# Variance of the first graph's first layer from two ScalarE squares instead of VectorE batch statistics, in a four-layer graph kernel

## The chip, the cores and the metric

The kernel runs on 8 cores of one Trainium2 chip. The batch holds 16 graphs; each core computes two of them, graph 0 and graph 1 of that core, and no core talks to another. The time of an execution is device microseconds (us) of the slowest core. A profile shows one execution: the engines are TensorE (PE, its weight loads PEld), VectorE (DVE), ScalarE (ACT), GpSimd (POOL) and the DMA queues that SyncE (SP) and GpSimd issue to.

## The reference, cut to what matters

```python
def _layernorm(x, eps=1e-5):
    m = jnp.mean(x, axis=-1, keepdims=True)
    v = jnp.var(x, axis=-1, keepdims=True)
    return (x - m) / jnp.sqrt(v + eps)

def _L0_gnn_ref(x, adj, theta, W_h, W_t, b_t):        # layer 0; layer 2 has the same form
    norm = ((jnp.sum(jnp.abs(adj), axis=-1) + 1e-06) ** (-0.5))[..., None]
    f_hom = jnp.einsum('bnm,bmd->bnd', adj, (x @ theta) * norm) * norm
    gate = jax.nn.sigmoid(x @ W_t + b_t)
    return jax.nn.elu(gate * f_hom + (1.0 - gate) * (x @ W_h))

x = _layernorm(x + _L0_gnn_ref(x, adj, ...))          # gated layer 0
x = _layernorm(x + _L1_gnn_ref(x, adj, ...))          # layer 1: three products with adj in a row
x = _layernorm(x + _L2_gnn_ref(x, adj, ...))          # gated layer 2
x = _layernorm(x + _L3_gnn_ref(x, adj, ...))          # layer 3: adj @ (x @ W) + bias
```

x is 16 x 1024 x 256, adj 16 x 1024 x 1024, all in fp32. With y = x + elu(out), the layernorm of a row of 256 needs its mean and its variance; elu(v) is computed as max(v, 0) + exp(min(v, 0)) - 1.

## The kernel before

A graph's 1024 rows are 8 tiles (t = 0 to 7) of 128 partitions by 256; two tiles are a pair (u = 0 to 3). The work is a list of eight steps, layer by layer and graph by graph: step 0 is layer 0 of graph 0, step 1 is layer 0 of graph 1, step 2 is layer 1 of graph 0, and so on. A step first takes the turned x through the weights ("through weights", lines 479 to 520), then multiplies with the adjacency (`product`, lines 544 to 579). Each matmul operand is split in a high and a low fp32r part: ScalarE writes the high part (`f_hi` L847, `xt_hi` L713), VectorE the remainder (`f_lo` L1072, `xt_lo` L1008). Every engine has its own instruction list, in an order written out by hand; engines wait for each other through counting semaphores.

While graph 0 goes through step 0, graph 1's adjacency is still arriving. Its rows come in tiles through five staging buffers (`stage_adj`, issued by SP at L408, at most five ahead). For each of them ScalarE sums the absolute values (`degrees`, L751) and VectorE ORs the bits into a flag (`mask`, L969 and L975); both must be done before SP may load the next row tile into that buffer. For graph 1 row tiles 0, 1 and 2 are looked at in step 0's products at t = 5, 6, 7 and row tiles 3 to 7 in step 1's pass through the weights at t = 0 to 4 (`LOOKS`, lines 71 to 74). The transposed adjacency of graph 1 comes in two loads of 2 MB, issued by GpSimd at L1261, the second one behind `find_norms(1, 1)`.

The part that the change touches is the end of a gated step, per pair u:
- VectorE mixes the products with the gates (L1107, L1111), ScalarE computes the exponential (L813, L815), and VectorE's `residual` writes y by two instructions of 128x512 (L1136: max(mixed, 0) + x; L1140: exp - 1 added).
- `residual` then takes two batch statistics of 128x256 (L1154, L1155) and two aggregates (L1159), which give mean and variance in `mean_var`.
- GpSimd's `inverse_deviation` makes 1/sqrt(var + eps) and -mean times that (L1294 to L1300), and ScalarE's `normalise` writes the normalised x (L822, two of 128x256).

For step 0, `residual` of pairs 0 and 1 stands in step 0's own products at t = 3 and t = 5, that of pairs 2 and 3 in step 1's products ahead of t = 0 and t = 2. Behind them on VectorE come the reads of step 1's products (L1107) and the remainders `xt_lo` of the turned x for step 2 (from t = 3). On ScalarE, `normalise` of pair 0 stands at t = 7 of step 0's products, of pair 1 at t = 2 of step 1's pass through the weights, of pairs 2 and 3 at t = 1 and t = 4 of step 1's products. In ScalarE's list for step 0's products, at t = 7: row tile 2 of graph 1, `normalise` of pair 0, `exponential` of pair 2; then the split of a weight (L828), then step 1's pass through the weights with row tile 3.

Of the kernel before, what the change touches and what calls it, by code (L numbers as in the profile page):

```python
# [14 lines left out]
ALU = mybir.AluOpType  # L15
ACT = mybir.ActivationFunctionType
# [3 lines left out]
P = 128  # L20
# [104 lines left out]
class Signal:  # L125
# [4 lines left out]

    def at(self, step, n):

        return sum(self.counts.get(layer, 0) for layer, _ in ORDER[:step.place]) + n


def gnn_stack(nc, x, adj_rows, adj_t, weights, small, out):
# [9 lines left out]
    with ExitStack() as ctx:  # L146
# [42 lines left out]
        odd_graph = sb("odd_graph", [1, SLOTS], I32)  # L189
        stats = sb("stats", [P, 2, 6])  # L190
        mean_var = sb("mean_var", [P, T, 2])
        rstd = sb("rstd", [P, T])
        shift = sb("shift", [P, T])

# [91 lines left out]
        dve_last = signal("dve_last", every(T))  # L286
        dve_act = signal("dve_act", {0: PAIRS, 1: PAIRS, 2: PAIRS})
        dve_y = signal("dve_y", {0: PAIRS, 1: PAIRS, 2: PAIRS})
        dve_stats = signal("dve_stats", every(PAIRS))
        dve_mean = signal("dve_mean", every(PAIRS))  # L290

        pool_shifted = signal("pool_shifted", {0: PAIRS})
        pool_norm = signal("pool_norm", {0: PAIRS})
# [415 lines left out]
        def _(act):  # L709
# [105 lines left out]
                nc.scalar.activation(expo[:, u % 2], expo[:, u % 2], ACT.Exp, scale=-1.0).then_inc(act_exp.sem, 1)  # L815


            def normalise(step, u):

                for t in (2 * u, 2 * u + 1):  # L820
                    act.wait_ge(pool_shift.sem, pool_shift.at(step, u + 1))
                    last = nc.scalar.activation(xs[step.slot][:, t, :], y_buffer(step, u)[:, t % 2, :], ACT.Identity,  # L822
                                                scale=rstd[:, t:t + 1], bias=shift[:, t:t + 1])
                last.then_inc(act_x.sem, 1)
# [37 lines left out]
            for step in FRONT:  # L862
                before = step.before()
                for t in range(T):
                    for tile in looked_at(step, False, t):
                        degrees(*tile)
                    if step.layer == 0 and t == MARK_BEFORE[step.slot]:
                        mark(step)
                    act.wait_ge(pe_x.sem, pe_x.at(step, t + 1))
                    if step.gated:  # L870
                        if before is not None and t % 2 == 0:
                            side_free(step, t)
                        nc.scalar.activation(side[:, t, :], x_bank(step, t)[:, D:2 * D], ACT.Copy)
                    high_part(step, t)
                    if step.place == 0 and t == TURNED_FIRST - 1:
                        for u in range(TURNED_FIRST, PAIRS):
                            turned(step, u)
                    if step.gated and t >= 1:
                        tanh(step, t - 1)
                    if step.gated and step.layer and t in (2, 4, 6):  # L880
                        shares(step, t // 2 - 1)
                    if before is not None:
                        if before.gated and t == (1 if step.gated else 5):
                            exponential(before, PAIRS - 1)
                        if step.gated and t in normalise_places(step):
                            normalise(before, 1 + normalise_places(step).index(t))
                if step.gated:
                    tanh(step, T - 1)
                    for u in range(PAIRS - 1 if step.layer else 0, PAIRS):
                        shares(step, u)  # L890
                if step.layer == 0:
                    end_sums(step)
                if before is not None and not step.gated:
                    normalise(before, 1)
                    if step.layer == LAST:
                        normalise(before, 2)
                for stage in range(step.last_stage + 1):
                    for t in range(T):
                        for tile in looked_at(step, True, t):
                            degrees(*tile)  # L900
                        if step.place == 1 and t in (1, 4):
                            normalise(before, 2 + t // 4)
                        if before is not None and not step.gated and stage == 0:
                            if step.layer == CHAIN and t in (2, 4):
                                normalise(before, 1 + t // 2)
                            if step.layer == LAST and t == 1:
                                normalise(before, 3)
                        if stage < step.last_stage:
                            act.wait_ge(pe_product.sem, pe_product.at(step, stage * T + t + 1))
                            nc.scalar.activation(f_hi[:, f_buffer(step, stage + 1), t, :], product_bank(step, stage, t),  # L910
                                                 ACT.Copy, scale=norms[:, step.slot, INV_SUM, t:t + 1]
                                                 ).then_inc(act_f_hi.sem, 1)
                        else:
                            if t == (5 if step.layer == LAST else 7):
                                normalise(step, 0)
                            if 3 <= t < 3 + PAIRS:
                                if step.after().layer == LAST:
                                    part(FINAL[0], t - 3)
                                else:
                                    turned(step.after(), t - 3)  # L920
                            if step.gated and t in (3, 5, 7):
                                exponential(step, t // 2 - 1)
                    if step.place == 0:

                        act.wait_ge(load_second, 16)
                        split_weights(range(FIRST, EARLY))
                    if step.place == LATE_SPLIT and stage == 0:

                        act.wait_ge(load_late, 16)
                        act.wait_ge(pe_logit.sem, pe_logit.at(STEPS[1], T))  # L930
                        split_weights(range(EARLY, MATRICES))
# [27 lines left out]
        def _(dve):  # L959
# [155 lines left out]
            def statistics_free(step, u):  # L1115
                if u:
                    dve.wait_ge(dve_mean.sem, dve_mean.at(step, u))
                elif step.before():
                    dve.wait_ge(dve_mean.sem, dve_mean.at(step.before(), PAIRS))


# [6 lines left out]
            def residual(step, u):  # L1128
# [4 lines left out]
                if step.gated:  # L1133
# [3 lines left out]
                                                   ALU.add).then_inc(dve_act.sem, 1)  # L1137
                    dve.wait_ge(dve_act.sem, dve_act.at(step, u + 1))
                    dve.wait_ge(act_exp.sem, act_exp.at(step, u + 1))
                    nc.vector.scalar_tensor_tensor(to, expo[:, u % 2], -1.0, to, ALU.add,  # L1140
                                                   ALU.add).then_inc(dve_y.sem, 1)
                elif step.layer == CHAIN:
# [103 lines left out]
        def _(pool):  # L1246
# [41 lines left out]


            def inverse_deviation(step, u):  # L1290
                pool.wait_ge(dve_mean.sem, dve_mean.at(step, u + 1))
                pool.sem_inc(waits_apart, 1)
                at = rstd[:, 2 * u:2 * u + 2]
# [155 lines left out]
```

## Time and profile before

| | us |
|---|---|
| median of 3 runs (all: 316.93, 328.55, 317.74) | 317.74 |
| the profiled execution | 316.99 |
| its span on the slowest core (core 6) | 315.2 |
| spans of cores 0 to 7 | 315.1, 313.8, 313.3, 313.6, 313.9, 312.6, 315.2, 312.9 |
| busy on core 6: PE, DVE, ACT, POOL | 292.4, 216.0, 168.1, 122.9 |

A span runs from the first to the last instruction of a core; the execution's time lies 1.8 us over the longest of them. Busy shares are means over stages with different limits: on core 6 DMA moves data nearly without a break until about 71 us, and from then on hardly any until the end.

### The profile page before, as it was taken

To read this page: it belongs to the slowest core of one execution; us is meant where nothing else is said; L and a number is where in the kernel's file an instruction comes from. 1 tells how busy PE (TensorE), PEld (TensorE's weight loads), DVE (VectorE), ACT (ScalarE), POOL (GpSimd) and SP (SyncE) were. 2 spreads that over 40 slices of the span, in tenths; PEclk is the share of its full clock that TensorE was granted. 3 is DMA by queue.
4 is the path that set the end of the run, shared out by engine and by line. 5 is a ranking of instruction groups with operands and counts; after the bars stand their busy time and mean duration, and the time that the engine had idled before them with its cause. 6 is when DMAs were issued, how large, how long until landed. Compare 5 with 4: busy or idle time off the path is not lost.

```text
span 315.2 us, 5781 instructions; the slowest of 8 cores (312.6 to 315.2 us)
## 1 busy us (share of the span) xinstructions
PE 292.4 (93%) x2120; PEld 274.7 (87%) x2120; DVE 216.0 (69%) x475; ACT 168.1 (53%) x360; POOL 122.9 (39%) x213
## 2 busy tenths in 40 slices
PE   2599998899989899999999999999999999999990
PEld 1488897779989899999999999989998999788990
DVE  0698389778997774368764437684797659984483
ACT  2699648996756242124531202498368864644341
POOL 0163624327648400015840001434143322877653
PEclk9999999999999999999999999999999999999997
DMA  7999999991000000000000000000000000000042
GB/s 141 363 332 336 285 266 338 316 305 42 2 1 2 0 2 0 2 0 3 0 2 0 2 0 2 0 2 2 2 1 0 2 0 2 1 0 2 0 168 104
DMA packets 6846, 23.87 MB, mean 76 GB/s; under 512 B 672, under 2 KB 1056, under 8 KB 6560
## 3 DMA queue, kind: packets, MB, share of 16 engines
q1 hardware_dynamic: 4608, 15.08, 15.5%
q0 software_dynamic: 2208, 8.39, 8.4%
q8 instruction: 19, 0.31, 0.4%
q14 instruction: 11, 0.09, 0.1%
HBM read 21.37 MB, written 2.10 MB: 74 GB/s over the span
## 4 chain that ended last, share of the span: by engine, by line
PE 59%; DMA 15%; DVE 12%; ACT 4%; issue 4%; POOL 3%; SPq 2%; DVEq 0%; POOLq 0%; ACTq 0%
PE product_ps L571 33%; DMA stage_adj<-in_adj_rows 11%; PE product_ps L621 9%; PE x_ps L504 6%; DMA adj<-in_adj_t 4%; PE product_ps L504 2%; PE logit_ps L518 2%; PE product_ps L518 2%; PE turn_ps L461 2%; DVE y L1140 2%; DVE mixed L1107 2%; PE x_ps L657 1%; DVE y L1136 1%; ACT f_hi L751 1%; DVE f_lo L1072 1%
## 5 line engine op out<-in xcount | busy, mean ns | idle before, releaser
L571 PE MATMUL product_ps<-f_hi,adj 128*128 128x256 f32 x640 | 158.0, 287 | 2.1 <-DVE side L1086 1.1
L571 PE MATMUL product_ps<-f_lo,adj 128*128 128x256 f32 x640 | 155.1, 283 | 0.0
L571 PEld LDWEIGHTS product_ps<-f_hi,adj 128*128 128x128 f32 x640 | 122.6, 192 | 4.1 <-DVE side L1086 1.5
L571 PEld LDWEIGHTS product_ps<-f_lo,adj 128*128 128x128 f32 x640 | 122.7, 192 | 0.0
L1294 POOL TENSOR_SCALAR rstd<-mean_var 128x2 f32<-128x2 f32 x31 | 8.0, 259 | 125.5 <-DVE mean_var L1159 124.8
L822 ACT ACTIVATE x<-y,shift,rstd 128x256 f32<-128x256 f32 x62 | 33.8, 593 | 38.6 <-POOL shift L1300 38.6
L713 ACT ACTIVATE xt_hi<-turn_ps 128x512 fp32r<-128x512 f32 x24 | 14.0, 593 | 43.2 <-PE turn_ps L461 43.2
L1072 DVE SCALAR_TENSOR_TENSOR f_lo<-product_ps,norms,f_hi 128x256 fp32r<-128x256 f32 x40 | 19.2, 480 | 25.5 <-ACT f_hi L910 25.1
L910 ACT ACTIVATE f_hi<-product_ps,norms 128x256 fp32r<-128x256 f32 x32 | 14.5, 472 | 34.9 <-PE product_ps L571 34.9
L1086 DVE SCALAR_TENSOR_TENSOR side<-product_ps,norms,side 128x256 f32<-128x256 f32 x48 | 22.6, 474 | 9.7 <-PE product_ps L571 9.7
L504 PE MATMUL x_ps<-w_hi,xt_hi 128*128 128x512 f32 (+1 forms) x64 | 24.3, 379 | 4.1 <-DVE w_lo L1165 3.3
L621 PE MATMUL product_ps<-adj,f_hi 128*128 128x512 f32 (+1 forms) x80 | 26.6, 348 | 0.2 <-DVE f_lo L1014 0.2
L621 PE MATMUL product_ps<-adj,f_lo 128*128 128x512 f32 (+1 forms) x80 | 26.4, 347 | 0.0
L1298 POOL TENSOR_TENSOR rstd<-rstd,minus_half 128x2 f32<-128x2 f32 x31 | 23.4, 754 | 2.6
L504 PE MATMUL x_ps<-w_lo,xt_hi 128*128 128x512 f32 (+1 forms) x64 | 23.9, 374 | 0.0
L504 PE MATMUL x_ps<-w_hi,xt_lo 128*128 128x512 f32 (+1 forms) x64 | 23.8, 371 | 0.0
L1008 DVE TENSOR_TENSOR xt_lo<-turn_ps,xt_hi 128x512 fp32r<-128x512 f32 x24 | 16.3, 684 | 8.6 <-ACT xt_hi L713 8.6
L1107 DVE SCALAR_TENSOR_TENSOR mixed<-product_ps,norms,gate 128x256 f32<-128x256 f32 x32 | 14.8, 475 | 10.3 <-PE product_ps L571 10.3
L461 PE MATMUL turn_ps<-identity,x 128*128 128x128 f32 x96 | 15.0, 285 | 6.2 <-DMA x<-in_x 6.1
L1287 POOL TENSOR_TENSOR side<-side,stage_adj 128x512 f32<-128x512 f32 x12 | 16.0, 1336 | 10.1 <-ACT gate L804 10.1
L751 ACT ACTIVATE f_hi<-stage_adj 128x1024 fp32r<-128x1024 f32 x16 | 17.1, 1067 | 4.9 <-DMA stage_adj<-in_adj_rows 4.9
L1072 DVE SCALAR_TENSOR_TENSOR f_lo<-x_ps,norms,f_hi 128x256 fp32r<-128x256 f32 x24 | 11.6, 482 | 10.7 <-ACT f_hi L847 10.4
(144 smaller groups left out, 607.1 us busy)
## 6 DMA issues: line engine op xcount, KB each, us to landing
stage_adj<-in_adj_rows SPq DMA_DIRECT2D x16, 512.0 KB, 10.8
adj<-in_adj_t POOLq DMA_DIRECT2D x8, 512.0 KB, 10.7
adj<-in_adj_t POOLq DMA_DIRECT2D x2, 2048.0 KB, 15.6
x<-in_x SPq DMA_DIRECT2D x4, 512.0 KB, 7.2
stage_adj<-in_weights SPq DMA_DIRECT2D x1, 1024.0 KB, 7.3
out<-x SPq DMA_DIRECT2D x1, 1024.0 KB, 3.9
out<-x SPq DMA_DIRECT2D x3, 256.0 KB, 3.1
gate<-in_weights SPq DMA_DIRECT2D x1, 512.0 KB, 8.1
```

What stands on the lines that cost most here:

```text
L461: last = nc.tensor.transpose(turn_ps[u % 2][:, k, t * P:(t + 1) * P], xs[s][:, 2 * u + t, k * P:(k + 1) * P], identity[:, :])
L504: last = nc.tensor.matmul(x_bank(step, t)[:, 0:width * D], x_part[:, k, tile], w_part[:, k, first:first + width, :], start=n == 0, stop=n ...
L571: last = nc.tensor.matmul(product_bank(step, stage, t), block, f, start=(m == 0 and part is f_hi), stop=(m == T - 1 and part is f_lo))
L621: last = nc.tensor.matmul(unit_bank(step, i)[:, at:at + width], f, block, start=(m == 0 and part is f_hi), stop=(m == T - 1 and part is f_lo))
L751: nc.scalar.activation(unread, stage_adj[:, r, :].rearrange("p (t d) -> p t d", d=D), ACT.Abs, accum_out=sums[:, step.slot, 0, m:m + 1]).t ...
L822: last = nc.scalar.activation(xs[step.slot][:, t, :], y_buffer(step, u)[:, t % 2, :], ACT.Identity, scale=rstd[:, t:t + 1], bias=shift[:, ...
L1008: nc.vector.tensor_tensor(xt_lo[:, :, at], turn_ps[u % 2][:, :, :], xt_hi[:, :, at].bitcast(F32), ALU.subtract).then_inc(dve_xt.sem, 1)
L1072: nc.vector.scalar_tensor_tensor(f_lo[:, b, t, :], source, scale, f_hi[:, b, t, :].bitcast(F32), ALU.mult, ALU.subtract).then_inc(dve_f.se ...
L1086: nc.vector.scalar_tensor_tensor(side[:, t, :], source, norms[:, s, CONV + stage + 1, t:t + 1], side[:, t, :], ALU.mult, ALU.add).then_inc ...
L1107: nc.vector.scalar_tensor_tensor(mixed[:, u % 2, t % 2, :], source, norm_of(step, t), gate[:, t, :], ALU.mult, ALU.mult).then_inc(dve_last ...
L1287: nc.gpsimd.tensor_tensor(pair(side, u), pair(side, u), rest(step, u), ALU.mult).then_inc(pool_gate.sem, 1)
L1298: nc.gpsimd.tensor_tensor(at, at, minus_half[:, 0:2], ALU.pow).then_inc(pool_rstd.sem, 1)
```

## The change

For step 0 alone (graph 0, layer 0), the second instruction of y is given out in two instructions of 128x256 with an accumulated sum each (`y_sums`), and VectorE returns: no batch statistics and no aggregates. ScalarE has a new function `spread` per pair: it waits for y, makes minus the mean by a Copy of 128x2, waits for it, and runs two Squares of 128x256 with minus the mean as bias and an accumulated sum each (`squares`); their outputs go into the used-up `expo`. `spread` of pair 0 stands at t = 4 of step 0's products, ahead of `turned` (L713) of that t; of pair 1 at t = 7 behind `exponential`; of pair 2 at t = 0 of step 1's products; of pair 3 at t = 3 there, ahead of `turned` and `exponential`. GpSimd waits for the squares, scales them and adds eps in one instruction, takes the power and the product, three instructions in a chain instead of four.

```diff
+            def spread(step, u):
+                act.wait_ge(dve_y.sem, dve_y.at(step, u + 1))
+                nc.scalar.activation(minus_mean[:, 2 * u:2 * u + 2], y_sums[:, 2 * u:2 * u + 2], ACT.Copy,
+                                     scale=-1.0 / D).then_inc(act_minus_mean.sem, 1)
+                act.wait_ge(act_minus_mean.sem, act_minus_mean.at(step, u + 1))
+                for t in (2 * u, 2 * u + 1):
+                    last = nc.scalar.activation(expo[:, u % 2, t % 2, :], y_buffer(step, u)[:, t % 2, :], ACT.Square,
+                                                bias=minus_mean[:, t:t + 1], accum_out=squares[:, t:t + 1])
+                last.then_inc(act_squares.sem, 1)
...
                         for tile in looked_at(step, True, t):
                             degrees(*tile)
+                        if step.place == 1 and t == 0:
+                            spread(before, 2)
+                        if step.place == 1 and t == 3:
+                            spread(before, 3)
+                        if step.place == 0 and t == 4:
+                            spread(step, 0)
                         if step.place == 1 and t in (1, 4):
                             normalise(before, 2 + t // 4)
...
                             if step.gated and t in (3, 5, 7):
                                 exponential(step, t // 2 - 1)
+                            if step.place == 0 and t == 7:
+                                spread(step, 1)
...
                     dve.wait_ge(act_exp.sem, act_exp.at(step, u + 1))
+                    if step.place == 0:
+                        for t in (2 * u, 2 * u + 1):
+                            last = nc.vector.scalar_tensor_tensor(to[:, t % 2, :], expo[:, u % 2, t % 2, :], -1.0,
+                                                                  to[:, t % 2, :], ALU.add, ALU.add,
+                                                                  accum_out=y_sums[:, t:t + 1])
+                        last.then_inc(dve_y.sem, 1)
+                        return
                     nc.vector.scalar_tensor_tensor(to, expo[:, u % 2], -1.0, to, ALU.add,
                                                    ALU.add).then_inc(dve_y.sem, 1)
...
             def inverse_deviation(step, u):
+                if step.place == 0:
+                    pool.wait_ge(act_squares.sem, act_squares.at(step, u + 1))
+                    pool.sem_inc(waits_apart, 1)
+                    at = rstd[:, 2 * u:2 * u + 2]
+                    nc.gpsimd.tensor_scalar(at, squares[:, 2 * u:2 * u + 2], 1.0 / D, LN_EPS, ALU.mult,
+                                            ALU.add).then_inc(pool_var.sem, 1)
+                    pool.wait_ge(pool_var.sem, pool_var.at(step, u + 1))
+                    nc.gpsimd.tensor_tensor(at, at, minus_half[:, 0:2], ALU.pow).then_inc(pool_rstd.sem, 1)
+                    pool.wait_ge(pool_rstd.sem, pool_rstd.at(step, u + 1))
+                    nc.gpsimd.tensor_tensor(shift[:, 2 * u:2 * u + 2], minus_mean[:, 2 * u:2 * u + 2], at,
+                                            ALU.mult).then_inc(pool_shift.sem, 1)
+                    return
```

The rest of the diff declares the three small tiles and the two semaphores and adapts the counts, since step 0 no longer signals statistics.

## Rows read from the trace of the kernel before

**Rows 1.** Span and granted clock of the two slowest cores.

```profile
core 0: 315.1 us, clock 0.994
...
core 6: 315.2 us, clock 0.995
```

**Rows 2.** Chain that ended last, core 6: start us, us, what.

```profile
71.02 0.50 PE product_ps L571 x2
...
76.43 0.89 DVE mixed L1107 x2
...
92.92 1.66 PE x_ps L504 x12
```

**Rows 3.** Windows of ACT, core 6: stretch, length, busy (count), PEclk, DMA share, GB/s.

```profile
60.47:71.00 10.53, 10.53 (x28) 1.00 0.93 301
```

**Rows 4.** Timeline of ACT, core 0: start, us, line, what, count [idle before, releaser].

```profile
45.09 1.06 ACT L751 ACTIVATE f_hi<-stage_adj 128x1024 fp32r<-128x1024 f32 x1 [1.60 <-DMA stage_adj<-in_adj_rows]
...
51.68 1.06 ACT L751 ACTIVATE f_hi<-stage_adj 128x1024 fp32r<-128x1024 f32 x1 [2.25 <-DMA stage_adj<-in_adj_rows]
52.65 0.18 ACT L751 ACTIVATION_READ_ACCUMULATOR f_hi<-stage_adj 128x1 f32 x1
52.74 1.07 ACT L822 ACTIVATE x<-y,shift,rstd 128x256 f32<-128x256 f32 x2
...
60.27 1.05 ACT L751 ACTIVATE f_hi<-stage_adj 128x1024 fp32r<-128x1024 f32 x1
```

**Rows 5.** Timeline of ACT, core 6, 57 to 63 us.

```profile
57.00 1.06 ACT L751 ACTIVATE f_hi<-stage_adj 128x1024 fp32r<-128x1024 f32 x1 [0.24 <-DMA stage_adj<-in_adj_rows]
...
58.68 0.41 ACT L798 ACTIVATE gate<-gate 128x256 f32<-128x256 f32 x1
58.99 0.63 ACT L813 ACTIVATE expo<-mixed 128x512 f32<-128x512 f32 x1
...
60.47 1.06 ACT L751 ACTIVATE f_hi<-stage_adj 128x1024 fp32r<-128x1024 f32 x1 [0.18 <-DMA stage_adj<-in_adj_rows]
```

**Rows 6.** Groups of ACT by form, core 6: busy us, mean ns.

```profile
L792 ACT ACTIVATE sums<-sums 128x8 f32<-128x8 f32 x2 | 0.5, 232 | 0.0
```

**Rows 7.** Timeline of ACT, core 1.

```profile
57.44 0.42 ACT L798 ACTIVATE gate<-gate 128x256 f32<-128x256 f32 x1 [0.89 <-DVE gate L1065]
```

**Rows 8.** Timeline of DVE, core 6: pair 3's end, then two halves in a row.

```profile
78.67 0.69 DVE L1140 SCALAR_TENSOR_TENSOR y<-expo,y 128x512 f32<-128x512 f32 x1
79.40 0.43 DVE L1154 BATCH_NORM_STATS2 stats<-y 128x6 f32<-128x256 f32 x1
...
80.46 0.85 DVE L1107 SCALAR_TENSOR_TENSOR mixed<-product_ps,norms,gate 128x256 f32<-128x256 f32 x2
...
81.95 0.69 DVE L1008 TENSOR_TENSOR xt_lo<-turn_ps,xt_hi 128x512 fp32r<-128x512 f32 x1
...
85.06 0.46 DVE L1107 SCALAR_TENSOR_TENSOR mixed<-product_ps,norms,gate 128x256 f32<-128x256 f32 x1
85.44 0.68 DVE L1008 TENSOR_TENSOR xt_lo<-turn_ps,xt_hi 128x512 fp32r<-128x512 f32 x1
```

**Rows 9.** Timeline of ACT, core 6, 80 to 83 us.

```profile
80.51 0.57 ACT L713 ACTIVATE xt_hi<-turn_ps 128x512 fp32r<-128x512 f32 x1
80.99 0.62 ACT L813 ACTIVATE expo<-mixed 128x512 f32<-128x512 f32 x1
81.64 0.63 ACT L815 ACTIVATE expo<-expo 128x512 f32<-128x512 f32 x1
```

**Rows 10.** Timeline of PE, core 6: its idle time in 86 to 93 us.

```profile
91.76 0.38 PE L504 MATMUL product_ps<-w_hi,xt_hi 128*128 128x256 f32 x1 [0.80 <-DVE mixed L1107]
...
92.92 0.36 PE L504 MATMUL x_ps<-w_hi,xt_hi 128*128 128x256 f32 x1 [0.18 <-DVE f_lo L1072]
```

**Rows 11.** Line L1261, GpSimd's loads of graph 1's transposed adjacency, core 6.

```profile
L1261 POOL DMA_DIRECT2D adj<-in_adj_t x2: 858/860/862, 41.9 to 57.3; - x2
...
DMA to landing us min/median/max: 12.8/15.6/18.4
```

**Rows 12.** Line L852, ScalarE's only table load, core 6: duration ns min/median/max.

```profile
L852 ACT ACT_TABLE_LOAD  x1: 1283/1283/1283, 0.7 to 0.7; - x1
```

More of the change, by code:

```diff
@@ L131, in at @@
     def at(self, step, n):
-        return sum(self.counts.get(layer, 0) for layer, _ in ORDER[:step.place]) + n
+        return sum(self.counts.get(place, self.counts.get(place[0], 0)) for place in ORDER[:step.place]) + n
 def gnn_stack(nc, x, adj_rows, adj_t, weights, small, out):
@@ L191, in gnn_stack @@
         mean_var = sb("mean_var", [P, T, 2])
+        y_sums = sb("y_sums", [P, T])
+        minus_mean = sb("minus_mean", [P, T])
+        squares = sb("squares", [P, T])
         rstd = sb("rstd", [P, T])
@@ L288, in gnn_stack @@
         dve_y = signal("dve_y", {0: PAIRS, 1: PAIRS, 2: PAIRS})
-        dve_stats = signal("dve_stats", every(PAIRS))
-        dve_mean = signal("dve_mean", every(PAIRS))
+        dve_stats = signal("dve_stats", {(0, 1): PAIRS, 1: PAIRS, 2: PAIRS, LAST: PAIRS})
+        dve_mean = signal("dve_mean", {(0, 1): PAIRS, 1: PAIRS, 2: PAIRS, LAST: PAIRS})
+        act_minus_mean = signal("act_minus_mean", {(0, 0): PAIRS})
+        act_squares = signal("act_squares", {(0, 0): PAIRS})
         pool_shifted = signal("pool_shifted", {0: PAIRS})
@@ L1117, in statistics_free @@
                     dve.wait_ge(dve_mean.sem, dve_mean.at(step, u))
-                elif step.before():
+                elif step.place > 1:
                     dve.wait_ge(dve_mean.sem, dve_mean.at(step.before(), PAIRS))
```

## The prediction, made before the changed kernel was run

> **What bounds the kernel now.** I read four views in this order. First the spans of the cores: cores 0 and 6 end together [rows 1] and the other six over 1 us earlier (the table above), so two cores set the time. Then the chain that ended last on core 6. The reader is to see that up to 71.02 it runs over DMA, ScalarE and VectorE, that step 1's product starts on TensorE there, and that between 76.43 and 92.92 the chain leaves TensorE once more and runs on VectorE only [rows 2]. Then the windows and the timelines of ScalarE. From 60.47 to 71.00 ScalarE is busy for all of it [rows 3]: row sums, high parts, tanh. It is not the data that is late in that stretch but ScalarE itself. Before it, core 0 waits 2.25 us for graph 1's row tile 2 and from 51.68 on never again [rows 4]; core 6 has two small waits for rows left, 0.24 and 0.18 us [rows 5]. Last, the timeline of TensorE: in the VectorE stretch it stands idle for 0.80 and 0.18 us because VectorE reads the products late [rows 10].
>
> So the change moves work from an engine that is late after 76 us onto one that is late before 71 us. Two places decide.
>
> **The price of one `spread` on ScalarE.** The Copy of 128x2 has its nearest row in the 128x8 Copy, 0.23 us [rows 6]; the Squares wait until it has ended. A Square of 128x256 with one per-partition operand has no row. The tanh of that size with none takes 0.31 us until the next starts (58.68 to 58.99) [rows 5]; the normalisation with two takes 1.07 for a pair, 0.54 each [rows 4]. I take the middle, 0.43. Reading the accumulator costs 0.09 until the next instruction starts (52.65 to 52.74), at most its whole 0.18 [rows 4]. Sum: 0.23 + 2 x (0.43 + 0.09) = 1.27, and a little for the wait on its own semaphore: 1.3 us. Bounds: 0.23 + 2 x (0.31 + 0.09) = 1.0 and 0.23 + 2 x (0.54 + 0.18) = 1.7.
>
> **The price on VectorE.** Removed per pair: two statistics and two aggregates, from 79.40 to 80.46, 1.06 us [rows 8]. Added: the 128x512 instruction, 0.73 from its start to what follows it (78.67 to 79.40), becomes two of 128x256. One of that size and kind takes 0.38 until the next starts (85.06 to 85.44) [rows 8]. VectorE's accumulator read has no row; I take ScalarE's 0.09, with bounds of nothing and 0.18 [rows 4]. That is 2 x 0.47 = 0.94 instead of 0.73. Net gain 1.06 - 0.21 = 0.85 us per pair (1.03 to 0.67 by the bounds), with four pairs in the step.
>
> **Pair 0** (t = 4 of step 0). ScalarE waits here for y and then for its own Copy, and behind it stand `turned` of pair 1, whose high part TensorE and VectorE need, and row tile 0. On core 0 ScalarE was idle for 1.60 us here, waiting for that row at 45.09 [rows 4], room for one `spread` of 1.3 but not for a late y as well; so I put the delay of row tile 0 at 0 to 0.4 us. What it can delay further is SP's refill of that staging buffer, with row tile 5; but ScalarE comes to tile 5 later in any case (next part), so this stays hidden. Cost: nothing. If the cover were gone, it would be the 0.4.
>
> **Pair 1** (t = 7 of step 0). Here nothing covers it. `spread` comes behind the wait for row tile 2, not ahead of it, so the 2.25 us of idle time on core 0 can't hold it. On core 0 everything behind, row tiles 3 to 7, the tanhs and the last high part, moves by 1.3 us up to TensorE's start of the product. On core 6 the waits of 0.24 and 0.18 are eaten up first [rows 5]: 1.3 - 0.42 = 0.88. VectorE's earlier finish doesn't help on these two cores, as ScalarE waits for nothing of it there. GpSimd's `find_norms` behind ScalarE, and with it the second load of the transposed adjacency, move likewise: issued at 57.3 and landed 12.8 later, at 70.1 [rows 11], it comes at about 71.4, while the product, itself later, wants its first tile only after four tiles of the leading blocks. Not late.
>
> **Pair 2** (t = 0 of step 1's product). ScalarE is free then, until `normalise` needs GpSimd; VectorE, free sooner, waits for TensorE's first product. Neither counts: 0.
>
> **Pair 3** (ahead of t = 2 on VectorE, t = 3 on ScalarE). VectorE is on the chain. Its reads come at 79.61 instead of 80.46, a gain of 0.85. But on ScalarE `spread` stands ahead of `turned`: y ready at 79.6, plus 1.3 makes 80.9, so `xt_hi` starts there instead of 80.51 and ends 0.57 later, at about 81.5 [rows 9]. VectorE's `xt_lo`, at 81.95 before [rows 8], could come at 81.1 and waits until 81.5: 0.4 of the gain is left. The exponential behind it (80.99 to 82.27 [rows 9]) moves 0.4 as well, to 82.7, and VectorE wants it at about 82.8. So the chain into 92.92 is 0.4 shorter relative to TensorE's start, and TensorE's idle 0.98 there falls to about 0.6 [rows 10]. What is late next is ScalarE's `turned`, ahead of it `spread`.
>
> GpSimd has one instruction less per pair and one wait more, behind squares that come about 1.3 us after y, where the statistics took 1.06: no row tells of anyone waiting on that difference at pairs 0 to 2; for pair 3 it is bounded by 0.4 us either way.
>
> **Sum.** Core 0: 315.1 + 1.3 - 0.4 = 316.0. Core 6: 315.2 + 0.9 - 0.4 = 315.7. Core 0 becomes the slowest, 316.0; the profiled execution, 316.99, lay 1.8 over its longest span of 315.2, which makes 317.8. The median of the runs shown, 317.74, is 0.75 over the profiled execution; I keep to the execution's own count and leave that 0.75 to the range. A measurement of this kernel can tell about 2%, 6.3 us, from no change, so my forecast is no change that it can tell.
>
> **Rivals.**
> 1. *VectorE's relief counts in full and ScalarE's work is covered.* On core 1 ScalarE waits 0.89 us for VectorE's gate at 57.44 [rows 7], which VectorE's earlier finish would remove and `spread` would fill; were the slow cores like it, pair 1 would cost 0.4 only, and if `turned` at pair 3 weren't late, 0.85 would come back: 316.99 + 0.4 - 0.85 = 316.5, and 316.1 if all is covered. Against it: the two cores that set the time show no such wait. Chance 0.2.
> 2. *VectorE's new instructions run at half their rate.* Both operands and the output are fp32 in SBUF, and the sums ride on it. 256 elements more cost 0.69 - 0.46 = 0.23 us [rows 8], so a pair would take 0.46 longer, y of pair 3 is ready at 80.1, `xt_hi` ends at 82.0, and the 0.4 of gain at pair 3 is gone: core 0 at 316.4, time 318.2. Nothing here accumulates on VectorE, so no row speaks for or against. Chance 0.17. (The Trainium skill, Vector Engine (DVE) Microarchitecture Reference, Points that are easy to get wrong, has this as a rule: this instruction's shape with two sources in SBUF that are not bf16 halves its throughput, no read port being left for the accumulator. L1140 without a sum has such sources and runs at 0.69 us for 512, in line with 0.46 for 256 from PSUM [rows 8], so the trace shows no halving for the sources alone.)
> 3. *Slower: Square needs a table load of its own.* ScalarE loads its table once, 1.28 us [rows 12], for all that it computes now. If Square weren't in that set, each `spread` would be framed by two loads, 2.57 us. At pair 1 and at pair 3 these lie on the path (at pair 0 and 2 the row wait and the wait for GpSimd take most): 317.8 + 2 x 2.57 = 322.9. It decides from the first Square on, and the 2% begin at 323.3, within reach if pair 0 counts too. Chance 0.04. (The Trainium skill, ScalarE: Activation LUTs, Table sets: the hidden batching unit, says that each set has one expensive anchor and that cheap functions stand in every set as filler; its Precision budgets put square with relu, identity and abs, and Relu, Abs, Identity and Exp run here behind a single load [rows 12]. That speaks against this rival.)
>
> **How the numbers follow.** My forecast has 0.55, the rivals 0.2, 0.17 and 0.04, and 0.04 is left for what I don't see. The range: at the bottom rival 1 at 316.1, less 0.1; at the top the dear end of `spread` (0.4 more before 71 us, and the same again at pair 3, which leaves no gain there: 318.6) and the 0.75 of the median: 319.4. It leaves out little more than rival 3. Faster by over 2% (under 310.6) no case gives, 0.01; slower by over 2% only half of rival 3, 0.02; within 2% 0.97.
>
> **What would show it.** In the changed kernel's profile: a `spread` of 1.0 to 1.7 us behind the exponential of pair 2 on ScalarE; ScalarE packed from there to the product's start on the slowest core, and that start about 1 us later than 71.02 on a core like 0 or 6; VectorE going from y to the reads of the products without statistics, then waiting for `xt_hi` at step 1's t = 3; TensorE's idle time near 92 us reduced but not gone; VectorE's half instructions at about 0.47 each; one table load. I am wrong if the product starts no later, if VectorE's relief shows in full (idle time near 92 us gone), or if a second table load appears.

## The result, and the profile after

The changed kernel took 319.45 us (median of five runs), the kernel before 317.18 in the same comparison (median of five). The ratio is 1.0064, with an interval of 1.0039 to 1.009: no change at the level of 2%, but slower by 1.2 to 2.9 us. (One execution of each five, 328.55 before and 342.75 after, was some per cent slower than the rest, and the ratios here are formed without such executions, so they differ a little from the quotients of the medians.) The forecast was 317.8, and the median lies 0.05 us above the end of the range. The profiled execution took 319.49; its slowest core is core 4.

Spans of three cores after; [rows 1] answer to them. Cores 0 and 6, the slowest before, are not the slowest now:

```profile
core 0: 315.7 us, clock 0.994
...
core 4: 317.7 us, clock 0.995
...
core 6: 313.9 us, clock 0.995
```

A span shows too little here, since the cores come to the stretch in question up to 1.6 us apart before and 4.2 after. So I set four marks and compare the stretches between them, on the same core. A: ScalarE's `xt_hi` at t = 3 of step 0's products, its first piece of work after a long wait. B: the small matmul of the row flags, which TensorE runs in the first tile of step 1's product. C: the matmul of `x_ps` that waits for VectorE's `f_lo` (the second row of [rows 10]). D: the matmul that waits for VectorE's `side` in step 2's product. Timelines of ACT and PE, core 4, before:

```profile
41.70 0.60 ACT L713 ACTIVATE xt_hi<-turn_ps 128x512 fp32r<-128x512 f32 x1 [4.17 <-PE turn_ps L461]
...
70.13 0.19 PE L469 MATMUL turn_ps<-marks,ones 128*1 128x1 f32 x2
...
91.60 0.36 PE L504 MATMUL x_ps<-w_hi,xt_hi 128*128 128x256 f32 x1 [0.17 <-DVE f_lo L1072]
...
105.23 0.39 PE L571 MATMUL product_ps<-f_hi,adj 128*128 128x256 f32 x1 [0.80 <-DVE side L1086]
```

The same on core 4 after, with the rows of TensorE that had to wait in between:

```profile
43.37 0.60 ACT L718 ACTIVATE xt_hi<-turn_ps 128x512 fp32r<-128x512 f32 x1 [4.89 <-PE turn_ps L466]
...
72.89 0.19 PE L474 MATMUL turn_ps<-marks,ones 128*1 128x1 f32 x2
...
88.11 0.63 PE L466 MATMUL turn_ps<-identity,x 128*128 128x128 f32 x4 [0.47 <-DVE xt_lo L1032]
...
93.61 0.38 PE L509 MATMUL product_ps<-w_hi,xt_hi 128*128 128x256 f32 x1 [0.80 <-DVE mixed L1131]
...
94.77 0.36 PE L509 MATMUL x_ps<-w_hi,xt_hi 128*128 128x256 f32 x1 [0.18 <-DVE f_lo L1096]
...
100.02 0.38 PE L576 MATMUL product_ps<-f_hi,adj 128*128 128x256 f32 x1 [0.24 <-DVE f_lo L1096]
...
109.17 0.39 PE L576 MATMUL product_ps<-f_hi,adj 128*128 128x256 f32 x1 [1.21 <-DVE side L1110]
```

The reader is to subtract: A to B went from 28.43 to 29.52 us, B to C from 21.47 to 21.88, C to D from 13.63 to 14.40. From D to the end it is 208.67 before and 208.53 after, so on this core nothing behind D counts. Up to TensorE's last matmul that holds on all cores: D to its start is 201.22 to 201.28 before and 201.13 to 201.23 after. Only what follows that matmul varies from core to core; cores 1 and 7 end 0.8 and 1.2 us later behind D than before. The other cores give the same three stretches:

| stretch | before | after |
|---|---|---|
| A to B | 28.42 to 28.46 on five cores, 28.93 on core 3, 30.69 and 30.66 on cores 0 and 6 | 29.49 to 29.52 on all |
| B to C | 21.45 to 21.47 | 21.87 to 21.88 |
| C to D | 13.63 to 13.66 | 14.36 to 14.40 on six, 13.78 and 13.77 on cores 0 and 2 |

So there are three losses: about 1.08 us before the product starts (on cores whose row tiles came in time), 0.41 on the way to C, and 0.74 between C and D. Their sum is 2.2, about what the medians show. The span of the slowest core in these two executions is put together otherwise: core 4 after ends 2.5 us above core 6 before, of which 2.6 is that it came to A later, and from A to B it was 1.1 quicker than core 6, which had late row tiles. When a core comes to A differs in both directions (39.13 to 43.37 us after, 40.12 to 41.70 before), and A lies ahead of the first changed instruction; so the argument rests on the stretches. TensorE's idle time at 0.80 and 0.18 us [rows 10] is all still there at 93.61 and 94.77, and a wait of 0.47 at 88.11 stands before it: what the forecast wanted to see shortened by 0.4 got longer by 0.4.

### The profile page after: what moved, and what is told of

The parts are those of the page before. It is cut to its first block, busy times and chain, and to the rows that moved or that the text cites. A ratio compares the mean times of both kernels' runs of the same rounds, so it can differ in the third digit from the quotient of the medians.

```text
span 317.7 us, 5785 instructions; the slowest of 8 cores (313.9 to 317.7 us)
## 1 busy us (share of the span) xinstructions
PE 294.6 (93%) x2120; PEld 275.3 (87%) x2120; DVE 213.6 (67%) x471; ACT 172.4 (54%) x380; POOL 122.1 (38%) x209
## 4 chain that ended last, share of the span: by engine, by line
PE 56%; DVE 13%; ACT 11%; DMA 9%; issue 4%; POOL 4%; SPq 2%; DVEq 0%; ACTq 0%; POOLq 0%
PE product_ps L576 31%; PE product_ps L626 9%; PE x_ps L509 6%; DMA adj<-in_adj_t 4%; DMA stage_adj<-in_adj_rows 4%; ACT f_hi L756 3%; DVE y L1160 2%; PE product_ps L509 2%; PE product_ps L523 2%; PE logit_ps L523 2%; PE turn_ps L466 2%; DVE y L1171 2%; PE x_ps L662 1%; DVE mixed L1131 1%; ACT x L838 1%
## 5 line engine op out<-in xcount | busy, mean ns | idle before, releaser
L1337 POOL TENSOR_SCALAR rstd<-mean_var 128x2 f32<-128x2 f32 x27 | 6.4, 237 | 123.2 <-DVE mean_var L1190 122.7
L1341 POOL TENSOR_TENSOR rstd<-rstd,minus_half 128x2 f32<-128x2 f32 x27 | 19.3, 715 | 2.3
```

Source lines behind the costliest of these rows:

```text
L1341: nc.gpsimd.tensor_tensor(at, at, minus_half[:, 0:2], ALU.pow).then_inc(pool_rstd.sem, 1)
```

## The experiments

My theory began with two separate causes: `spread` of pairs 0 and 1 on a packed ScalarE (A to B), and `spread` of pair 3 standing ahead of a high part that VectorE waits for (B to C), with the loss from C to D as a consequence of the second. After the first four runs a third cause took the place of that consequence: a short pause of VectorE whose place depends on the place in its instruction list. The rival for it was that VectorE and GpSimd only meet out of step because everything is 0.4 us late. Of the runs, the first four shared one chip and the second four another; each was compared with the kernel before on its own chip (medians 319.49 and 319.57). "Rows in time" are the cores whose stretch A to B no late row tile lengthens.

| run | ratio and interval | A to B, rows in time | B to C | C to D |
|---|---|---|---|---|
| e1_late_pairs | 1.0004 (0.9981 to 1.0026) | 28.43 | 21.87 | 13.64 |
| e2_early_pairs | 1.0014 (0.9992 to 1.0035) | 29.50 | 21.46 | 13.64 |
| e3_reorder | 1.0057 (1.0034 to 1.0081) | 29.5 | 21.76, on two cores 22.01 and 22.02 | 14.37 |
| e4_spread1_early | 1.0038 (1.0008 to 1.0068) | 29.90 | 21.87 | 14.38 |
| e5_pad6 | one execution, 319.65 us | 29.5 | 21.87 | 13.63 |
| e6_pad12 | one execution, 319.4 us | 29.5 | 21.87 | 13.64 |
| e7_reorder2 | 1.0006 (0.9988 to 1.0024) | 29.5 | 20.75 | 14.37 |
| e8_late_reorder2 | 0.9976 (0.996 to 0.9991) | 28.45 | 20.75 | 13.64 |

**Pairs 2 and 3 alone, and pairs 0 and 1 alone.** The other two pairs keep their batch statistics.

```diff
+def by_squares(step, u):
+    return step.place == 0 and u in NEW        # (2, 3) in the first run, (0, 1) in the second
...
-                    if step.place == 0:
+                    if by_squares(step, u):
```

> Pairs 0 and 1 of step 0 keep the batch statistics on VectorE, pairs 2 and 3 are made by the two squares. Theory (two separate losses): the spread of pair 1 is 1.2 us of uncovered ScalarE work before step 1's product, the spread of pair 3 makes the turned high part late, and VectorE falls out of step with GpSimd afterwards. Then the stretch from row tile 2's row sum to the marks matmul is back at 19.6 to 20.6 us (changed kernel 20.8), marks to the VectorE-bound x_ps matmul stays at 21.9 (before 21.5), and the time is about 1.002 to 1.004 of before. Rival (the loss is all in the late pairs): ratio 1.006 as in the changed kernel. Rival (only the arrival of rows differed by chance): ratio 1.000 and marks to the end 243.8 as before.

> The other half: pairs 0 and 1 by two squares, pairs 2 and 3 with batch statistics. Theory (two separate losses): row tile 2's row sum to marks at about 20.8 us, marks to the x_ps matmul back at 21.5, the stretch behind it at 13.6, ratio 1.002 to 1.004. Rival (all of the loss is at the late pairs): ratio 1.000. Rival (all of it is before the product): ratio 1.006 with marks to the end 243.8.

Without `spread` of pairs 0 and 1 the stretch A to B is back at 28.43 where the row tiles came in time; without that of pairs 2 and 3 the stretch B to C is back at 21.46. So the first two losses belong to these pairs and are independent. C to D is 13.64 in both. With either half alone that third loss is gone; in the first run B to C is as late as in the change, so being late there does not bring it.

Both ratios came out below the 1.002 to 1.004 that I had expected. In time e1 shows 0.1 us of its 0.41 and e2 0.45 of its 1.08, but the intervals reach up to 0.8 and 1.1 us, so the times alone decide neither. On this chip too some cores have late row tiles: in e1, whose lists up to B are the old ones, the mean over the eight cores from A to B is 29.25, in e2 29.73, a difference of 0.48. The reading is that a late row tile covers a part of `spread`, as the forecast had it for pair 0, and that the whole 1.08 is lost where none is late; with one profiled execution of each this is argued and not shown.

**ScalarE's order in step 1's product.** The exponential of step 1's pair 0 goes ahead of `normalise` of pair 2, and `spread` of pair 3 behind `turned`.

```diff
-                        if step.place == 1 and t == 3:
-                            spread(before, 3)
+                        if step.place == 1 and t == 1:
+                            act.wait_ge(act_squares.sem, act_squares.at(before, 3))
+                            exponential(step, 0)
...
+                            if step.place == 1 and t == 3:
+                                spread(before, 3)
```

> All four pairs by two squares, but on ScalarE in step 1's product the exponential of its pair 0 comes ahead of the normalisation of pair 2 (in the 2.3 us that ScalarE waits for GpSimd there), and the spread of pair 3 comes behind the turned high part of t = 3. Theory (the late high part eats VectorE's gain): VectorE's wait of 1.06 us for the high part goes, marks to the x_ps matmul falls from 21.9 to 21.2 to 21.5, the time falls by 0.4 to 0.7 us against the changed kernel, ratio about 1.004. Rival (GpSimd's chain behind the squares is what is late, not the order on ScalarE): marks to x_ps stays at 21.9 as the normalisation of pair 3 comes later still.

On six cores B to C came down by 0.12 only, on cores 2 and 7 it got 0.14 longer, and I had expected 0.4 to 0.7. The time, 1.0057, is not distinct from that of the change. VectorE's first wait for `xt_hi` was gone, but one of the same kind came back at the next. Timelines of DVE and ACT, core 1 of that run:

```profile
84.45 1.09 ACT L838 ACTIVATE x<-y,shift,rstd 128x256 f32<-128x256 f32 x2 [1.78 <-POOL shift L1334]
...
85.45 1.06 ACT L718 ACTIVATE xt_hi<-turn_ps 128x512 fp32r<-128x512 f32 x2
...
86.06 0.69 DVE L1035 TENSOR_TENSOR xt_lo<-turn_ps,xt_hi 128x512 fp32r<-128x512 f32 x1 [0.92 <-ACT xt_hi L718]
```

ScalarE stands for 1.78 us waiting for GpSimd's shift of pair 3, whose squares now come later, and the next high part stands behind `normalise` of pair 3. The same pattern one pair on: an instruction that waits for GpSimd is in front of one that VectorE waits for. So the rival was right in its step, `normalise` of pair 3 comes later still; that the order decides is what the next run tests.

**The same, with `normalise` of pair 3 one tile later.**

```diff
-                        if step.place == 1 and t in (1, 4):
+                        if step.place == 1 and t in (1, 5):
                             normalise(before, 2 + t // 4)
```

> All four pairs by squares with the order of the reordered kernel on ScalarE, and the normalisation of pair 3 one place later, at t = 5, behind the turned high part of t = 4. Theory (a ScalarE list in which a wait for GpSimd stands ahead of a turned high part eats VectorE's gain): VectorE's second wait, 0.92 us, goes too, and marks to the x_ps matmul falls from 21.8 to 20.9 to 21.1 us, below the 21.5 of before. Rival (TensorE's turn of pair 3 then comes late and takes the time back): 21.5 or more.

B to C falls to 20.75, 1.13 less than after and 0.72 less than before: with the order out of the way, VectorE's relief reaches TensorE. Could the order alone give this, without the squares? Before, VectorE shows no wait between its first reads of step 1's products and C on any core, so high parts that came sooner could not have started its work sooner; no run has the new order alone. On core 5 the idle time there is 0.32 and 0.17 us, against 0.80 and 0.18 [rows 10]; the timeline of PE:

```profile
92.35 0.39 PE L509 MATMUL product_ps<-w_hi,xt_hi 128*128 128x256 f32 x1 [0.32 <-DVE mixed L1134]
...
93.50 0.35 PE L509 MATMUL x_ps<-w_hi,xt_hi 128*128 128x256 f32 x1 [0.17 <-DVE f_lo L1099]
```

**`spread` of pair 1 ahead of row tile 2.** Where that row is late, the squares could run in ScalarE's wait for it.

```diff
                     for t in range(T):
+                        if step.place == 0 and t == 7:
+                            spread(step, 1)
                         for tile in looked_at(step, True, t):
...
-                            if step.place == 0 and t == 7:
-                                spread(step, 1)
```

> All four pairs by two squares, but the spread of pair 1 stands at t = 7 ahead of row tile 2's row sum instead of behind the exponential of pair 2. Theory (its price is that nothing covers it): on cores that wait for row tile 2 (0.9 to 2.3 us in the kernel before) it falls into that wait, so row tile 2's row sum to marks is 19.6 to 20 us there, and the slowest core gains up to 1.2 us, ratio 1.002 to 1.004; on cores whose row tile 2 is early nothing changes. Rival (ScalarE's time there is not on the path): ratio 1.006 as in the changed kernel.

A to B became longer, 29.90, on the cores whose rows came in time: on core 2 ScalarE comes to `spread` before y of pair 1 is there, and waits 0.26 us for it. I had expected no change on such cores. The case that the run was made for, a core that waits for row tile 2, does not occur in its profiled execution. Against after no gain shows in the time either (its ratio's interval overlaps that of the change).

**Six and twelve short instructions more on VectorE.** Each only increments a semaphore; they stand ahead of step 0's work, where VectorE is idle.

```diff
+                if step.place == 0:
+                    for _ in range(6):
+                        dve.sem_inc(waits_apart, 1)
```

> The changed kernel with six semaphore increments more in VectorE's list, put where it is idle ahead of step 0's reads of the products; they cost nothing there and shift every later VectorE instruction by six places. Theory (the 0.21 us gap between two aggregates at about 99 us goes by an instruction's place in the list, and VectorE then meets GpSimd out of step): the gap moves away from that place and the stretch from the x_ps matmul to the last VectorE-bound product goes from 14.4 back to 13.6 us. Rival (the gap and the 0.7 us come from VectorE and GpSimd being 0.4 us later there): both stay, 14.4 us.

> The same with twelve increments. Theory of the place in the list: again no gap at that aggregate, 13.6 us, unless another gap falls into the same stretch; rival: 14.4 us.

C to D is back at 13.63 and 13.64, on all eight cores (13.66 at most), while B to C stays at 21.87, or longer on one core. So the rival falls: being 0.4 us late does not make VectorE and GpSimd collide worse. What moved is a pause of VectorE that waits for nothing the profile shows. Timeline of DVE after, core 4, with the two instructions of step 2 that come behind it:

```profile
99.05 0.18 DVE L1190 BATCH_NORM_AGGREGATE mean_var<-stats 128x2 f32<-128x6 f32 x1
99.44 0.18 DVE L1190 BATCH_NORM_AGGREGATE mean_var<-stats 128x2 f32<-128x6 f32 x1 [0.21 <-issue]
...
104.16 1.82 DVE L1160 SCALAR_TENSOR_TENSOR y<-mixed,x 128x512 f32<-128x512 f32 x1
106.02 1.15 DVE L1171 SCALAR_TENSOR_TENSOR y<-expo,y 128x512 f32<-128x512 f32 x1
```

Before, the pause stands at 45.77 and 211.65, where nobody waits for VectorE. Timeline of DVE before, core 4:

```profile
45.77 0.18 DVE L1159 BATCH_NORM_AGGREGATE mean_var<-stats 128x2 f32<-128x6 f32 x1 [0.26 <-issue]
...
100.64 0.89 DVE L1136 SCALAR_TENSOR_TENSOR y<-mixed,x 128x512 f32<-128x512 f32 x1
101.56 1.67 DVE L1140 SCALAR_TENSOR_TENSOR y<-expo,y 128x512 f32<-128x512 f32 x1
```

And with six instructions more, core 4:

```profile
154.68 0.76 DVE L1096 SCALAR_TENSOR_TENSOR f_lo<-x_ps,f_hi 128x256 fp32r<-128x256 f32 x2 [0.23 <-issue]
```

With twelve more it is at 214.27. In the change, the pause stands in the stretch that VectorE bounds: TensorE waits 0.24 us for it at 100.02, and VectorE's two instructions for y then take 1.82 + 1.15 beside GpSimd instead of 0.89 + 1.67, so that the wait at D is 1.21 instead of 0.80. On cores 0 and 2, where the wait at D is 0.59, the loss is 0.13, though the pause is there too. What differs is which of the two engines comes first. Timelines of POOL and DVE after, core 4, then core 0:

```profile
104.13 1.30 POOL L1361 TENSOR_TENSOR side<-f_hi,f_lo 128x512 f32<-128x512 f32 x1
104.16 1.82 DVE L1160 SCALAR_TENSOR_TENSOR y<-mixed,x 128x512 f32<-128x512 f32 x1
...
102.46 1.85 POOL L1361 TENSOR_TENSOR side<-f_hi,f_lo 128x512 f32<-128x512 f32 x1
102.47 0.68 DVE L1160 SCALAR_TENSOR_TENSOR y<-mixed,x 128x512 f32<-128x512 f32 x1
```

Before, VectorE comes 0.31 to 0.37 us ahead of GpSimd here on all cores, and its instruction takes 0.89 to 0.94. After, GpSimd is 0.03 to 0.05 us ahead on six cores, and VectorE's takes 1.79 to 1.82; on cores 0 and 2 the two start within 0.02, and it is GpSimd's that takes longer.

**Only pairs 2 and 3 by squares, in the new order.** If the three causes are right, this keeps the gain and none of the losses.

> That order with pairs 0 and 1 back on batch statistics: ScalarE gets no work ahead of the product, and the late pairs keep VectorE's gain. Theory: row tile 0 to marks as before, marks to the x_ps matmul 20.9 to 21.1, 13.6 behind it, so 0.4 to 0.6 us less than before, ratio 0.998. Rival (nothing of VectorE's gain reaches TensorE): ratio 1.000 to 1.002.

Its edit is that of the first run and the two of the order together. A to B is 28.45 where rows came in time, B to C 20.75, C to D 13.64, and the time is 318.65 against 319.57: ratio 0.9976, interval 0.996 to 0.9991. At the level of 2% that is no change, but the interval lies below 1: it is faster than the kernel before, by 0.7 us by the stretches and 0.8 by the ratio, and so faster than the change too. TensorE's waits on core 5:

```profile
91.45 0.39 PE L521 MATMUL product_ps<-w_hi,xt_hi 128*128 128x256 f32 x1 [0.34 <-DVE mixed L1142]
...
92.60 0.35 PE L521 MATMUL x_ps<-w_hi,xt_hi 128*128 128x256 f32 x1 [0.17 <-DVE f_lo L1107]
...
106.21 0.39 PE L588 MATMUL product_ps<-f_hi,adj 128*128 128x256 f32 x1 [0.78 <-DVE side L1121]
```

## Why the prediction was right or wrong

That the change moves the time by less than 2%, and that `spread` before the product's start is its largest single price, held. Of the sum of +0.8 one term had the wrong sign and one was missing; the stretches give +2.2. That the median still came out beside the end of the range is owed to the allowances at its top, for a dearer `spread` and for the median, and neither of those is what happened.

**The price of `spread`: right.** Timeline of ACT after, core 4, pair 1:

```profile
55.35 0.18 ACT L825 ACTIVATE minus_mean<-y_sums 128x2 f32<-128x2 f32 x1
55.56 0.51 ACT L829 ACTIVATE expo<-y,minus_mean 128x256 f32<-128x256 f32 x1
55.98 0.19 ACT L829 ACTIVATION_READ_ACCUMULATOR expo<-y,minus_mean 128x1 f32 x1
56.07 0.49 ACT L829 ACTIVATE expo<-y,minus_mean 128x256 f32<-128x256 f32 x1
56.47 0.19 ACT L829 ACTIVATION_READ_ACCUMULATOR expo<-y,minus_mean 128x1 f32 x1
56.56 0.62 ACT L844 ACTIVATE w_hi<-y 128x512 fp32r<-128x512 f32 x1
```

From 55.35 to 56.56 it takes 1.21 us: 0.21 for the Copy, then 0.42 and 0.09 twice. The forecast had 1.3.

**The price on VectorE: a term too dear.** Two halves take 0.70 us from start to start (80.11 to 80.81 in the timeline of DVE under pair 3), where the old instruction with its statistics took 1.79 (78.67 to 80.46 [rows 8]). The gain is 1.09, the forecast had 0.85 with an upper bound of 1.03. Not all of it arrives: VectorE's second instruction for the next pair then falls beside GpSimd's product (1.29 us from 80.89 on) and takes 1.03 us, where it took 0.69 before. Timeline of DVE after, core 4:

```profile
81.71 1.03 DVE L1135 TENSOR_TENSOR mixed<-mixed,side 128x512 f32<-128x512 f32 x1
```

That leaves 0.75, of which the runs with another order show 0.72. A half takes 0.35, not 0.38: the row that I took it from reads PSUM. And the accumulator's read, for which I put 0.09, stands on the same start as the instruction behind it and costs nothing.

**Pairs 0 and 1: near in size on cores in time, by a sum that I had put together wrongly.** I had pair 0 at nothing and pair 1 at 1.3 or 0.88. Between row tiles 2 and 3, where `spread` of pair 1 stands, every core pays 1.22 more (3.74 to 4.96). On core 7, where no row tile was late before either, pair 0 has cost another 0.86 by row tile 2 (A to that tile: 7.90 before, 8.76 after), because ScalarE waits for y of pair 0 and then does the squares. What comes back is 1.01 between row tile 3 and B, where ScalarE no longer waits for VectorE's gate: 0.86 + 1.22 - 1.01 = 1.07. Timelines of ACT, core 7, before and then after:

```profile
56.83 0.42 ACT L798 ACTIVATE gate<-gate 128x256 f32<-128x256 f32 x1 [0.88 <-DVE gate L1065]
...
44.30 0.20 ACT L825 ACTIVATE minus_mean<-y_sums 128x2 f32<-128x2 f32 x1 [1.04 <-DVE y L1166]
```

That slack I had seen on core 1 [rows 7] and left to rival 1; that pair 0's cost and the slack nearly cancel, and leave about the 1.3 of pair 1, is luck. On core 4 row tiles 0 and 4 were late before, by 1.11 and 0.40 us; there the parts are 0.47 + 1.22 - 0.61 = 1.08. So the cover of pair 0 by a late row tile 0, which the forecast counted on, is a real one (0.47 is left instead of 0.86). On cores 0 and 6, on whose late row tiles the sum rested, no tile was late in the profiled execution after, so their A to B got shorter. Which cores have a late row tile changes from execution to execution; the steps should have been worked out for a core without one as well.

**Pair 2: no cost on its own, as forecast, but not for the stated reason alone.** VectorE's halves took 2.9 us there instead of 1.67, because they fell beside GpSimd (last section), and used up what the statistics had left: VectorE was not free sooner, and its wait for TensorE's first product is 0.56 us as before.

**Pair 3: the step that failed.** The forecast said: y is ready at 79.6, plus 1.3 makes 80.9, so `xt_hi` starts there, and 0.4 of the gain is left. It let `spread` start when y was ready. Timeline of ACT after, core 4:

```profile
78.49 0.19 ACT L829 ACTIVATION_READ_ACCUMULATOR expo<-y,minus_mean 128x1 f32 x1
80.97 1.09 ACT L838 ACTIVATE x<-y,shift,rstd 128x256 f32<-128x256 f32 x2 [2.29 <-POOL shift L1331]
81.97 0.19 ACT L825 ACTIVATE minus_mean<-y_sums 128x2 f32<-128x2 f32 x1
82.19 0.51 ACT L829 ACTIVATE expo<-y,minus_mean 128x256 f32<-128x256 f32 x1
...
83.19 0.58 ACT L718 ACTIVATE xt_hi<-turn_ps 128x512 fp32r<-128x512 f32 x1
```

`normalise` of pair 2 stands ahead of `spread` in ScalarE's list and waits for GpSimd until 80.97, 8.08 us after B. Before, it began 8.06 after B, at 79.51 on core 6: the time at which `xt_hi` starts in [rows 9], 80.51, was already its end. So `spread` isn't laid into the gap behind y but onto the end of `normalise`, its 1.22 counts in full, and `xt_hi` starts 10.30 after B instead of 9.06. Timeline of DVE after, core 4:

```profile
80.11 0.42 DVE L1166 SCALAR_TENSOR_TENSOR y<-expo,y 128x256 f32<-128x256 f32 x1
80.46 0.08 DVE L1166 DVE_READ_ACCUMULATOR y<-expo,y 128x1 f32 x1
80.46 0.42 DVE L1166 SCALAR_TENSOR_TENSOR y<-expo,y 128x256 f32<-128x256 f32 x1
80.81 0.08 DVE L1166 DVE_READ_ACCUMULATOR y<-expo,y 128x1 f32 x1
80.81 0.87 DVE L1131 SCALAR_TENSOR_TENSOR mixed<-product_ps,norms,gate 128x256 f32<-128x256 f32 x2
...
83.80 0.69 DVE L1032 TENSOR_TENSOR xt_lo<-turn_ps,xt_hi 128x512 fp32r<-128x512 f32 x1 [1.06 <-ACT xt_hi L718]
```

VectorE is done early, as forecast, and then waits 1.06 us for `xt_hi`. Its `xt_lo` comes 10.91 after B; before, 81.95 [rows 8] was 10.50 after B (71.45 on core 6). That is the +0.41. The runs with another order bear the step out: with `spread` and `normalise` of pair 3 behind the high parts, 0.72 of the relief arrives.

**What was missing.** The +0.74 from C to D is in no part of the forecast and in no rival. It goes with the number of instructions on VectorE's list: the change and the three runs with its count have it, the five runs with another count do not, and two of these five differ from the change by semaphore increments alone.

**The rivals.** Rival 1 has its condition met in part (the gates' wait is there, 0.85 to 0.89 us on four cores before) but not its result. Rival 2, half rate, falls: 0.35 us for a half with a sum, where the instruction of 512 without one took 0.73 from start to start [rows 8]. (The Trainium skill's rule, Vector Engine (DVE) Microarchitecture Reference, Points that are easy to get wrong, that this shape with two such sources in SBUF halves its throughput, was to give a half 0.23 us more than its 0.38, an estimate of about 0.6; the trace differs, and the measurement decides for these fp32 tiles.) Rival 3 falls: there is one table load with the old duration. Groups of ACT by form after, core 4:

```profile
L829 ACT ACTIVATE expo<-y,minus_mean 128x256 f32<-128x256 f32 x8 | 4.0, 501 | 0.1
...
L868 ACT ACT_TABLE_LOAD x1 | 1.3, 1283 | 0.7 <-PEq L1484 0.7
```

(So the trace agrees with the Trainium skill, ScalarE: Activation LUTs, Table sets: the hidden batching unit, that cheap functions ride in every set.)

**What stays open.** The sum of the stretches overstates two runs: e4 (1.47 + 0.41 + 0.74 = 2.6 us, where the interval ends at 2.2) and, slightly, e7 (1.08 - 0.71 + 0.73 = 1.1 us, where it ends at 0.8). The time is that of the slowest core; the mean span of the eight cores, over the executions that the ratios use, is nearer to the sums: 2.0 us above that of the kernel before in e4, 0.8 in e7, 0.7 in e2, and 0.8 below it in e8. Late row tiles that cover `spread` on some cores would explain the rest, but the kernel before has no trace on those chips, so this is argued and not shown. Why some row tiles land late, and what makes VectorE pause, was not settled.

## What to carry to other kernels

Work that is moved to another engine starts when that engine's list lets it, not when its data is ready: read off which instruction stands ahead of the new place and what that one waits for, for here the whole gain of pair 3 was lost behind a wait for GpSimd, and came back by reordering. Move only what the receiving engine can hide: two of the four pairs in a better order took 0.24% off the time, all four in the first order added 0.64%. Below one per cent, look at stretches between fixed marks on the same core rather than at spans, and count a pause of a few tenths, which shows at another place when the number of instructions changes, as part of the noise of any edit.

## What the runs showed of the hardware that was not expected

**A split instruction pays a collision twice.** At pair 2 VectorE's halves run beside GpSimd's products. Timelines of DVE and POOL after, core 4:

```profile
74.23 4.23 POOL L1318 TENSOR_TENSOR side<-side,stage_adj 128x512 f32<-128x512 f32 x3 [3.76 <-ACT gate L809]
...
74.46 1.40 DVE L1166 SCALAR_TENSOR_TENSOR y<-expo,y 128x256 f32<-128x256 f32 x1
...
75.80 1.51 DVE L1166 SCALAR_TENSOR_TENSOR y<-expo,y 128x256 f32<-128x256 f32 x1
```

A half that takes 0.42 us alone takes 1.40 and 1.51 here, about as long as one of GpSimd's three (4.23 / 3 = 1.41). The whole instruction before took 1.67 at the same place, once. (The Trainium skill, SBUF — State Buffer, Who interferes with whom, says that a VectorE instruction with two SBUF inputs contends with a GpSimd one that reads SBUF, and calls the contention an exclusive lock; the trace agrees, each half lasting about as long as one GpSimd instruction.)

**VectorE's pause.** In every profile (cores 0, 2, 4 and 5 of each), VectorE pauses for 0.20 to 0.27 us once or twice where it waits for nothing, at the same instruction on each core: at 45.77 and 211.65 before and at 99.44 and 275.57 after on core 4; with six and twelve semaphore increments more it is at 154.68 and 214.27. Counted in the VectorE instructions that the profile records, all these pauses stand behind 45 to 47, 134 to 137, 218 to 222, 303 to 308 or 402 to 404 of them, so at places some 90 instructions apart, and each kernel shows one or two of the five. A pause of 0.2 us cost up to 0.74 in a stretch that VectorE bounds, because VectorE then came to its next instruction just behind GpSimd instead of 0.3 us ahead of it.

**VectorE's accumulator read is free.** It is recorded with 0.08 us, but the next instruction has the same start (80.46 and 80.46, 80.81 and 80.81); ScalarE's costs 0.09 before the next starts (55.98 to 56.07).
